# The causal mask of the scores: added in PSUM by bf16 matmuls instead of selected by POOL behind the exps

**Profiler page.** How to read it: one execution, slowest core, us unless ns; L and a number is a source line. 1 busy time by engine, 2 the same in 40 slices (tenths; PEclk the granted TensorE clock), 3 DMA queues, 4 the chain that set the end, 5 groups by cost and what they waited for, 6 DMA issues and landing times.

```text
span 2794.3 us, 50746 instructions
## 1 busy us (share of the span) xinstructions
PE 2553.0 (91%) x20416; PEld 1568.5 (56%) x20416; DVE 1851.9 (66%) x2412; ACT 1614.5 (58%) x2104; POOL 982.3 (35%) x1137
## 2 busy tenths in 40 slices
PE   4889999999999999998999999998999999999997
PEld 4655555444576655554567665555447665554444
DVE  5566767867357677777546677777745767677761
ACT  1336565666745566556664556656666465655674
POOL 5434243222264434123135434314215452422113
PEclk9889999999999999999999999999999999999998
DMA  2211100100111110110021111110001201101000
GB/s 74 48 36 25 38 15 13 35 17 13 40 25 42 23 39 13 24 28 13 13 51 25 40 25 28 25 28 13 18 19 40 51 17 37 23 13 29 15 2 16
DMA packets 57080, 76.02 MB, mean 27 GB/s; under 512 B 11664, under 2 KB 31760, under 8 KB 56848
## 3 DMA queue, kind: packets, MB, share of 16 engines
q1 hardware_dynamic: 56848, 72.78, 10.8%
HBM read 11.93 MB, written 8.39 MB: 7 GB/s over the span
## 4 chain that ended last, share of the span: by engine, by line
PE 76%; ACT 9%; DVE 8%; issue 4%; POOL 2%; DMA 1%; SPq 0%; ACTq 0%; POOLq 0%; DVEq 0%
PE ring L837 35%; PE pvb L973 16%; PE ring L953 10%; PE ring L929 10%; ACT pw L821 7%; DVE part L745 6%; PE ring L833 3%; PE ring L937 2%; POOL xn L622 1%; ACT L821 1%; POOL pw L646 1%; DMA xs<-in_L_attn_x 1%; DVE xs L777 0%; DVE xs L716 0%; ACT gel L813 0%
## 5 line engine op out<-in xcount | busy, mean ns | idle before, releaser
L745 DVE TENSOR_REDUCE part<-ring 128x2 f32<-128x1024 f32 (+3 forms) x1152 | 1309.7, 1163 | 413.8 <-PE ring L937 208.8
L821 ACT ACTIVATE pw<-ring 128x1024 f32<-128x1024 f32 (+2 forms) x1152 | 1094.5, 980 | 746.0 <-PE ring L953 740.4
L929 PE MATMUL ring<-kbuf,qring 64*128 64x512 f32 (+3 forms) x2560 | 538.4, 429 | 79.9 <-ACT pw L821 45.5
L973 PE MATMUL pvb<-pw,vall 128*17 128x512 f32 (+3 forms) x5120 | 596.7, 539 | 13.9 <-ACT pw L821 6.5
L636 POOL TENSOR_TENSOR gl<-gel,gh 128x512 fp32r<-128x512 f32 x256 | 332.8, 1308 | 750.2 <-DVE gh L708 750.2
L953 PE MATMUL ring<-qring,kbuf 64*128 64x512 f32 (+3 forms) x2560 | 515.2, 425 | 80.4 <-ACT pw L821 46.9
L646 POOL TENSOR_SCALAR_AFFINE_SELECT pw<-pw 128x256 f32<-128x256 f32 (+1 forms) x384 | 186.7, 488 | 799.1 <-ACT pw L821 797.9
L929 PEld LDWEIGHTS ring<-kbuf,qring 64*128 64x128 f32 x2560 | 244.7, 189 | 341.2 <-ACT pw L821 120.5
L953 PEld LDWEIGHTS ring<-qring,kbuf 64*128 64x128 f32 x2560 | 229.7, 186 | 367.7 <-ACT pw L821 133.7
L708 DVE CAST gh<-gel 128x512 fp32r<-128x512 f32 x256 | 151.6, 593 | 257.3 <-ACT gel L813 176.1
L837 PE MATMUL ring<-w2h,gh 128*128 128x256 f32 x1024 | 311.2, 304 | 1.8 <-DVE xs L716 1.8
(11 more groups left out here) (86 smaller groups left out, 2511.5 us busy)
## 6 DMA issues: line engine op xcount, KB each, us to landing
kbuf<-dnh SPq DMA_DIRECT2D x128, 128.0 KB
qring<-dnh SPq DMA_DIRECT2D x128, 128.0 KB
xs<-in_L_attn_x SPq DMA_DIRECT2D x16, 512.0 KB, 3.9
kbuf<-dnl SPq DMA_DIRECT2D x64, 128.0 KB
qring<-dnl SPq DMA_DIRECT2D x64, 128.0 KB
out<-xs SPq DMA_DIRECT2D x16, 512.0 KB, 2.9
vall<-in_L_ffn_w SPq DMA_DIRECT2D x2, 1024.0 KB, 6.4
qring<-mhl SPq DMA_DIRECT2D x128, 8.0 KB
```

What stands on the lines that cost most here:

```text
L745: nc.vector.tensor_reduce(row, scores, axis=AX.X, op=ALU.max).then_inc(s_max, 1)
L821: nc.scalar.activation(pw[:, i % PSLOTS, :, 0:w], two(kind, x_)[:, :, 0:w], ACT.Exp, scale=SCALE).then_inc(s_exp, 1)
L929: last = nc.tensor.matmul(pair[:, u, a * w:(a + 1) * w], qring[rows, s % QSLOTS, q, i * P:(i + 1) * P], kbuf[rows, PAIRS * g + q, c * BLK: ...
L973: last = nc.tensor.matmul(pvb[32 * h:32 * h + VW, BLK - w:BLK], vall[:, kt, HG * g + h, :], pw[:, i % PSLOTS, h % 2, a:a + w], start=kt == ...
```

**Old kernel.**

| what | before |
|---|---|
| time, median of 3 runs | 2796.61 us (2795.61 to 2802.55) |
| profiled execution: time, span | 2796.01 us, 2794.3 us |
| granted TensorE clock, mean | 0.98 of full speed |
| TensorE busy | 2553.0 us (91%) |
| VectorE busy | 1851.9 us (66%) |
| ScalarE busy | 1614.5 us (58%) |
| POOL busy | 982.3 us (35%) |
| of it the selections behind the exps (L646), 384 | 186.7 us |

**Reference program.**

```python
att = jnp.einsum('bhqd,bhkd->bhqk', q, k) * scale
causal = jnp.tril(jnp.ones((Tt, Tt), dtype=bool))
att = jnp.where(causal[None, None], att, -jnp.inf)
att = jax.nn.softmax(att, axis=-1)
y = jnp.einsum('bhqk,bhkd->bhqd', att, v)
...
h = jax.nn.gelu(jnp.einsum('bse,eh->bsh', x, w1) + b1, approximate=False)
return jnp.einsum('bsh,he->bse', h, w2) + b2
...
x = x + 0.5 * _L0_ffn_ref(_layernorm(x, axis=-1), ...)
x = x + _L0_attn_ref(_layernorm(x, axis=-1), ...)
x = x + 0.5 * _L0_ffn_ref(_layernorm(x, axis=-1), ...)
```

**Modification.** On the four diagonal key tiles of each step, the scores of each head pair get four more matmuls with a bf16 mask, 128 columns each, added in PSUM onto the first 128 columns before the exp. POOL's 384 selections in `pw` go, and with them the semaphore `masked` and the wait of PV for it. The planner is told the new cost of these scores and no longer has the selections; its clock now counts whole nanoseconds, and ties between ready pieces go by the order in which they were listed. The plan, and so the orders and PSUM banks, is computed anew.

```diff
-    "POOL": dict(LN=NORMS, X=[(*x, t) for x in NORMS for t in range(2)], B=NORMS, C=UPS, S=DIAGS),
+    "POOL": dict(LN=NORMS, X=[(*x, t) for x in NORMS for t in range(2)], B=NORMS, C=UPS),
...
-            return w * 0.000427 + 0.013 * both if engine == "PE" else w * 0.001667 + 0.21
+            masked = 0.1 * both if x in DIAG_NO else 0.0
+            return w * 0.000427 + 0.013 * both + masked if engine == "PE" else w * 0.001667 + 0.21
...
+    def ns(time):
+        return round(1000 * time)
...
                     if (*x, p) in DIAG_NO:
-                        yield "POOL", "S", (*x, p)
                         yield "DVE", "V", (x[0] // NG, 1)
...
-                ready.append((when, kind, items[at], takes))
+                ready.append((when, len(ready), kind, items[at], takes))
...
-                else:
-                    i = S_NO[x_]
-                    gp.wait_ge(s_exp, i + 1)
-                    tri, heads = pw[:, i % PSLOTS, :, 0:P], [[0, 2]]
...
-                    nc.gpsimd.affine_select(out=tri, in_=tri, compare_op=ALU.is_ge, fill=0.0, base=0,
-                                            pattern=[*heads, [1, P]], channel_multiplier=-1).then_inc(s_mask, 1)
...
-                                                    qring[rows, s % QSLOTS, q, BLK - w:BLK], start=True, stop=True)
+                                                    qring[rows, s % QSLOTS, q, BLK - w:BLK], start=True,
+                                                    stop=kt < TPB * qb)
+                        if kt >= TPB * qb:
+                            for half in range(2):
+                                for u in range(2):
+                                    rows = slice(KR * u, KR * (u + 1))
+                                    last = nc.tensor.matmul(pair[:, u, a * w:a * w + P], behind[rows, half, :],
+                                                            sel[rows, half, :], start=False, stop=half == 1)
                     last.then_inc(s_sc, 1)
...
                     pe.wait_ge(s_exp, S_NO[newest] + 1)
-                    if kt >= TPB * qb:
-                        pe.wait_ge(s_mask, DIAG_NO[newest] + 1)
```

**Estimate beforehand.** The prediction took TensorE to bound the kernel, busy for 91% of the span. Added masks of 55 us, less 4.4 us of POOL waits and 12 us of bank waits, gave about +39 us: 2835 us, between 2815 and 2853.

**After the run.** Change in run time: +1.8%.

The changed kernel takes 2849.02 us (median; 2845.9 to 2850.88) beside 2798.9 us for the kernel before in the same set of runs: a ratio of 1.0178, 95% interval 1.0162 to 1.0194. In a later set of runs the ratio was 1.0204 (1.0185 to 1.0224). The forecast was 2835 us, between 2815 and 2853. The sign and the range held; the loss was underestimated, at 39 us where 50 us were measured, and the experiments find where.

What follows compares the result with a forecast made beforehand.

Steps and rivals of the forecast that it cites:

- The sign: Whole kernel: slower than before, by about 39 us; slower by over 0.3% was given a chance of 0.85.
- The price of a masked pair of heads: TensorE, diagonal key tiles: four mask matmuls of a head pair take 0.107 us, priced from the mask of the maxima.
- The full price for every pair: TensorE, diagonal scores: all 512 pairs pay the whole mask price, adding 55 us.
- The relief from earlier free slots: TensorE's waits: exp slots and PSUM banks free earlier, 12 us off, an eighth of 92.4 us, beside 4.4 us for POOL.
- rival of a faster kernel: TensorE's chain: half the bank waits (46 us) and about 28 us of POOL go, 2778 us; over 0.3% faster: 0.08.

**Why the size was off though the sign and the range held.**

**Main cause.** The kernel is slower because 2048 mask matmuls were put on TensorE, the engine that sets the time: it was busy for 91% of the span. With these matmuls alone, in unchanged orders and with POOL's work left in place, the kernel took 1.0203 of its time before (1.0178 to 1.0228), 54 to 56 us at an equal clock; with them taken out of the changed kernel the time was back at 1.0001 (0.9988 to 1.0015). POOL's 187 us of selections were worth far less when they went: 4 us by the plain ratio, 7 to 12 us at an equal clock. POOL was busy for 35% of the span, and TensorE waited for it only 4.4 us.

**The price of a masked pair of heads: right.** The forecast took 0.107 us for the four mask matmuls of a pair, from the starts of the same matmuls in the scores for the maxima, and 55 us for the 512 pairs. Measured, with the matmuls alone, were 53.9 and 55.6 us at two equal clocks (one run at each), or 0.105 to 0.109 us a pair; in the changed kernel's orders, 2846.2 us with the matmuls and 2788.6 us without, at clock 0.983, are 57.5 us apart. The timeline of the changed kernel (start us, us, engine, line) shows the masks of two pairs:

```profile
1506.45 0.36 PE L945 MATMUL ring<-qring,kbuf 64*128 64x256 f32 x2
1506.66 0.28 PE L953 MATMUL ring<-sel,behind 64*128 64x128 bf16 x4
1506.75 0.36 PE L945 MATMUL ring<-qring,kbuf 64*128 64x256 f32 x2
1506.96 0.29 PE L953 MATMUL ring<-sel,behind 64*128 64x128 bf16 x4
1507.17 0.66 PE L825 MATMUL ring<-ident,xn 128*128 128x128 f32 x4
```

A mask starts when its scores have passed, and the next piece starts 0.09 us after it, or 0.21 us where the shape of the tiles changes: TensorE goes from one to the next. The two halves of the rows work at once: of the four matmuls of a group the first two, one on each half, start 3 ns apart, and the other two 66 and 70 ns after the first (medians over the 512 groups of the changed kernel). The Trainium skill, page "TensorEngine Tiling (Array Packing)", section "Key Properties", says that different tiles can execute matmuls in parallel, and the trace agrees by these 3 ns. The Trainium skill, page "TensorE: Matmul & The Clock Gate", section "Wait — 56ns, not 53.3ns?", gives 55.6 ns from start to start for a warm matmul of 128 columns; two waves for 512 pairs would be 57 us, an estimate by that page, beside 54 to 58 us measured.

**The full price for every pair: right in the sum, not at every pair.** The forecast let no mask hide in TensorE's idle time. The kernel with the matmuls alone has the orders of the kernel before, so the two traces can be set side by side piece by piece. At 477 of the 512 pairs TensorE had not been waiting before the piece behind the scores, and the masks put that piece off by 54.4 us in all (median 0.102 us). At the other 35 it had been waiting, and there the masks went into the wait: 12.1 us of waits became 6.1 us, and the piece behind came even 3.4 us earlier after the scores, all 35 together. These few us came back elsewhere, 6.4 us over all other pieces where the clock was the same in both traces.

**The relief from earlier free slots: mis-sized, and not where it was put.** The forecast took off 16.4 us: 4.4 us for the named wait for POOL and 12 us, an eighth of 92.4 us, from TensorE's waits for PSUM banks that exps hold. In the orders of before, taking the selections away won 11.5 us at an equal clock without the mask matmuls, and 2845.57 - 2838.65 = 6.9 us with them (at clock 0.983: one run with the matmuls and the selections, two, on two chips, with the matmuls and without the selections). That is 7 where the sum had 16. And the bank waits stayed: 92.4 us before, 91.0 us with masks in and selections out. What shrank was the waits of PV, the matmuls with the values, all together: from 11.1 to 2.3 us without the masks, from 7.2 to 2.1 us with them. A bank wait ends when the exp has run, and POOL's selection came after the exp and only held a slot of `pw`.

The forecast's rival of a faster kernel, 2778 us, took half of the bank waits and 28 us of the chain that ended last. It called these POOL's 2%, but 2% of 2794.3 us are 56 us; 28 us are the 1% that the page of the kernel before gives the selections alone (L646):

```profile
PE ring L837 35%; PE pvb L973 16%; PE ring L953 10%; PE ring L929 10%; ACT pw L821 7%; DVE part L745 6%; PE ring L833 3%; PE ring L937 2%; POOL xn L622 1%; ACT L821 1%; POOL pw L646 1%; DMA xs<-in_L_attn_x 1%; DVE xs L777 0%; DVE xs L716 0%; ACT gel L813 0%
```

**The new plan: a step the forecast left out.** Its sum has no term for the new orders. The same work took 1.0204 of before in the new orders and 1.0166 in the old, on one chip: 10 us by medians, 5 to 9 us at an equal clock. Without the mask matmuls the new orders lost 8.6 us as well, so this loss does not depend on the matmuls. The new orders gave back most or all of what the selections' going had won.

Both misses made the forecast too low: 39 us, with 9 us less of relief and 5 to 9 us for the plan, are 53 to 57 us, and 54.5 us were measured at clock 0.983 (from 2791.7 to 2846.2 us). The parts were measured on the same runs as the whole, so that they add up is no further evidence.

What in the new orders costs these us is settled only in part. Without the mask matmuls TensorE's waits were 8.5 us longer in the new orders (229.4 against 220.9 us), as much as the loss, and the waits for banks that exps hold rose by the same (99.1 against 90.6 us), while the others together stayed. With the matmuls in, the bank waits were again longer (96.1 against 91.0 us), but waits for VectorE's maxima were shorter (48.0 against 54.2 us), and all waits together only 2.5 us longer (214.8 against 212.3 us). By the traces TensorE also changes the shape of its tiles 2047 times instead of 2032; by the rows above such a change costs 0.12 us more than a start within one shape, so 2 us, an estimate. The rest is open, and which part of the planner moved the orders (the costs, the whole nanoseconds, or the ties) was not tried apart.

**What to carry to other kernels.**

Price work that moves between engines by the engine that takes it, from a twin of the work in the trace; the time that the giving engine loses is no measure of the gain: here 187 us of POOL's work were worth 7 to 12 us, near the 4.4 us that TensorE waited for it. Where a change makes a planner or scheduler run anew, give the new order a term of its own, and run the new work in the old order to see it: here it was about as large as the gain from the selections' going. When effects of some 10 us in 2800 are compared, set the runs side by side at an equal granted clock.

**What the runs showed of the hardware that was not expected.**

Runs of one and the same kernel on one chip differ by their mean granted TensorE clock, and the time follows it closely: the kernel before took 2786.45 us at 0.984 and 2803.11 us at 0.978. The clock also differed with the kernel. On that chip the runs without the selections were granted 0.975 to 0.981, those with mask matmuls in the old orders and no selections 0.983 to 0.985, where the kernel before had 0.978 to 0.984. The windows of the kernel before (start and end in us, length, busy us of TensorE, its weight loads, VectorE, ScalarE and POOL with counts, then the granted clock, the DMA share and GB/s) show a stretch of low clock early on:

```profile
110.00:280.00 170.00, 154.72 (x1226) 96.61 (x1225) 112.69 (x155) 82.24 (x115) 61.11 (x78) 0.88 0.14 30
280.00:700.00 420.00, 388.56 (x3043) 222.03 (x3042) 311.03 (x367) 254.91 (x316) 122.44 (x141) 0.99 0.09 22
```

From 110 to 280 us the granted clock is 0.88, and from there to 700 us 0.99, with TensorE busy for 91% and 93%. The early stretch holds about a third of the missing clock of the whole execution (0.12 of 170 us, beside 0.02 of 2794.3 us). Why some kernels are granted a little more than others was not tested.
